# The inverse W transform of a 2-D Fourier convolution on Trainium2: one float32 matmul per tile, or three float32r passes on split operands, in all groups

## The chip, the cores and the metric

The kernel runs on one core of one Trainium2 chip. The metric is the device time of one execution in microseconds (us); less is better. TensorE (PE) multiplies matrices into PSUM, its weight loads are listed apart (PEld); VectorE (DVE), ScalarE (ACT) and GpSimd (POOL) work element by element; SyncE (SP) issues nearly all DMAs. The engines run their own instruction queues in order and meet by semaphores.

## What is computed

The input x is a float32 image of 256 x 256 pixels and 768 channels. The reference takes a real 2-D Fourier transform over the pixels, applies a two-layer complex perceptron per frequency (eight blocks of 96 channels), shrinks the result softly, transforms back and adds x.

```
xf = jnp.fft.rfft2(x, axes=(1, 2), norm='ortho').reshape(B, H, W // 2 + 1, nb, bs)
o1 = relu(compl_mul_add_act(xs, w1, b1))
o2 = softshrink(compl_mul_add_act(o1, w2, b2), 0.01)
out = jnp.fft.irfft2(xc, s=(H, W), axes=(1, 2), norm='ortho') + x
```

## The kernel before

Each Fourier transform is a multiplication with a constant matrix, first along W, then along H; on the way back along H, then along W. The work goes by eight groups of 96 channels. The spectrum between the W and H stages lies in DRAM (`s1_scratch`, `s2_scratch`).

- **Before the groups**, the forward W transform of 34 units runs alone (`fwd_alone`).
- **The walk** has 1032 steps, 129 (`KX`) for each group; a step treats one column of frequencies. In one step n PE multiplies, in this order: the forward H transform (`forward_h`, L462, float32, 4 matmuls), the first perceptron layer (`layer1`, L477 to L483, float32r), the inverse H transform (`inverse_h`, L509, three float32r passes), one tile of the forward W transform of the *next* group (`fwd_tile`, L538 or L541), one tile of the inverse W transform of the *group before* (`inv_tile`, L567 or L571), and the second layer (`layer2`, L496 and L497, float32). Group 0 (the first) has no inverse tile, group 7 no forward one.
- **After the groups**, the inverse W transform of the last 32 units runs alone (`inv_alone`, L567; `ALONE` = 224 is its first unit).

One unit of the W transforms has four tiles, so one tile for each step; there are 32 units (`GUNITS`) in a group. A tile is a matmul of 128 x 384. Two of the four tiles of each group's first unit are done in two pieces, of 96 and 288 columns (`lone`).

A tile of the inverse W transform is done in one of two ways, by the number j of its unit:

```
def inv_split(j):
    return INV_SPLIT <= j.first < ALONE
...
if not split:
    mm = nc.tensor.matmul(bank[:, cols], iw[:, rows, o], vmov[:, j.slot, form, o, cols],
                          start=True, stop=True)
    continue
for p, (data, part) in enumerate(((vmov_hi, 0), (vmov_hi, 1), (vmov_lo, 0))):
    mm = nc.tensor.matmul(bank[:, cols], iw_parts[:, part, rows, o], data[:, tile % 2, cols],
                          start=p == 0, stop=p == 2)
```

In the split way, ACT rounds the operand into `vmov_hi` (L643) and DVE subtracts to get the rest, `vmov_lo` (L823). Both are written at the end of the step before the tile's own, and the PE waits for `inv_lo_done`. PE's float32 matmul appears in the trace as two MATMUL instructions, a float32r one as one. `INV_SPLIT` is 192 before, so the units 192 to 223 are split, which are those worked on in group 7.

The order of each engine is that of the program. On DVE a step has `with_input` (L837, writes `sout`), `shrunk` (L858), `spec_lo` (L864), `shr_lo` (L871), and on some steps the folding of the forward tiles `wmov` (L807), the unfolding of the inverse ones `vw` (L882, L883), or the output rows `yt` (L895). On ACT a step has `above` (L653), `spec_hi` (L660), `shr_hi` (L668), `hid` (L675), `wout` (L620) and every second step `vev` (L628). POOL folds the input (`hf` L718 and L719, `pf` L744) and unfolds along H (`vp` L961 to L963). SP reloads a slot of `vmov` (`load_vmov`, L379) when the unit two before has been read: by the matmul (`inv_mm`) where it is not split, by the subtraction (`inv_lo_done`) where it is.

Of the kernel before, what the change touches and what calls it, by code (L numbers as in the profile page):

```python
# [64 lines left out]
GUNITS = QUAD // ROWS  # L65
# [8 lines left out]
BESIDE = GUNITS + LEAD  # L74
ALONE = WUNITS - GUNITS
FWD_WHOLE = 2 * GUNITS
INV_SPLIT = ALONE - GUNITS
SIN_SLOTS = 8


# [84 lines left out]
def spectral_conv(nc, x, w1, b1, w2, b2, fwd_w, inv_w, fwd_h, inv_h, out):  # L165
# [3 lines left out]
    with ExitStack() as ctx:  # L169
# [112 lines left out]
        def inv_split(j):  # L282
            return INV_SPLIT <= j.first < ALONE

# [45 lines left out]
        def _(sp):  # L330
# [48 lines left out]
            def load_vmov(j):  # L379
# [7 lines left out]
                if j.first >= 2:  # L387

                    if inv_split(j - 2):
                        sp.wait_ge(inv_lo_done, j.count(4, -4 - 4 * INV_SPLIT))  # L390
                    else:
# [56 lines left out]
        def _(pe):  # L448
# [96 lines left out]
            def inv_tile(j, tile):  # L545
# [10 lines left out]
                else:  # L556
                    if split:
                        pe.wait_ge(inv_lo_done, j.count(4, tile + 1 - 4 * INV_SPLIT))
                    if o:
# [54 lines left out]
        def _(act):  # L614
# [22 lines left out]
            def split_inv(j, tile):  # L637

                if tile == 0:
                    act.wait_ge(v_in[j.slot], j.uses(1, 2))  # L640
                if j.first > INV_SPLIT or tile >= 2:
                    act.wait_ge(inv_mm, j.count(4, tile - 1))
# [107 lines left out]
        def _(dve):  # L750
# [69 lines left out]
            def split_inv(j, tile):  # L820

                dve.wait_ge(inv_hi_done, j.count(4, tile + 1 - 4 * INV_SPLIT))
                nc.vector.tensor_tensor(vmov_lo[:, tile % 2], vmov[:, j.slot, tile // 2, tile % 2],  # L823
# [227 lines left out]
```

## Time and profile before

| | |
|---|---|
| median of 3 runs | 5832.29 us (5831.99 to 5832.59) |
| the profiled execution's own time | 5829.62 us |
| its span, first to last instruction | 5827.8 us |
| PE, PEld busy | 5692.6 us (98%), 4955.0 us (85%) |
| DVE, ACT, POOL busy | 72%, 53%, 56% of the span |
| mean DMA rate | 209 GB/s |

The profile is of one execution. Matmuls are pipelined and their recorded ends are modelled, so the durations of neighbours overlap; what a matmul costs in a full queue is read from the start of one to the start of the next. The time of one step is read from the first L462 of a step to the first L462 of the next.

### The profile page before, as it was taken

What the parts mean: (1) busy time and instruction counts of PE and PEld (TensorE: products, weight loads), DVE (VectorE), ACT (ScalarE), POOL (GpSimd) and SP (SyncE); (2) the same over time, 40 slices, a digit from 0 to 9 for tenths busy, and PEclk for the clock granted to TensorE, in tenths of its full rate; (3) what the DMA queues carried; (4) which work ended last, traced back from release to release, by engine and by line L of the source; (5) the groups of instructions that cost most, each with busy time, mean ns of one, the idle gap of its engine ahead of it and who ended that gap; (6) DMA issues with size and microseconds to landing.
All of it is one profiled execution on the core that took longest, in us unless ns stands there. A gap on an engine that the chain in (4) does not pass through costs nothing.

```text
span 5827.8 us, 114234 instructions
## 1 busy us (share of the span) xinstructions
PE 5692.6 (98%) x33586; PEld 4955.0 (85%) x33586; DVE 4196.2 (72%) x6652; ACT 3115.8 (53%) x5913; POOL 3246.1 (56%) x2632
## 2 busy tenths in 40 slices
PE   8999999999999999999999999999999999999975
PEld 4799998888888888888888888888888888999942
DVE  7777767777777777777777777777777776788865
ACT  3566655555555555555555555555555555566621
POOL 4444446666666666666666666666666664222245
PEclk9999999999999999999999999999999999999987
DMA  9755557777777777777777777777777776555577
GB/s 269 231 173 173 169 170 219 220 215 216 216 217 215 227 214 213 225 219 213 222 214 216 216 227 214 214 224 217 213 221 207 224 219 195 170 168 166 170 203 211
DMA packets 1922372, 1215.86 MB, mean 209 GB/s; under 512 B 1131570, under 2 KB 1921570, under 8 KB 1922084
## 3 DMA queue, kind: packets, MB, share of 16 engines
q1 hardware_dynamic: 1850244, 1185.62, 68.6%
q10 hardware_dynamic: 71840, 26.75, 1.7%
q8 instruction: 139, 2.28, 0.2%
q14 instruction: 149, 1.22, 0.1%
HBM read 608.06 MB, written 603.98 MB: 208 GB/s over the span
## 4 chain that ended last, share of the span: by engine, by line
PE 95%; issue 2%; POOL 1%; DVE 1%; DVEq 0%; POOLq 0%; DMA 0%; SPq 0%; ACT 0%; ACTq 0%
PE h_bank L462 15%; PE l_bank L497 12%; PE l_bank L496 12%; PE fwd_bank L541 9%; PE inv_bank L567 9%; PE l_bank L477 8%; PE l_bank L479 6%; PE l_bank L481 6%; PE ih_even L509 5%; PE ih_odd L509 5%; PE l_bank L483 4%; PE h_bank L534 1%; PE inv_bank L571 1%; PE fwd_bank L538 1%; PE fwd_bank L534 1%
## 5 line engine op out<-in xcount | busy, mean ns | idle before, releaser
L744 POOL TENSOR_TENSOR pf<-hf 128x384 f32<-128x384 f32 x856 | 870.7, 1048 | 1304.6 <-DVE wmov L807 1304.6
L653 ACT ACTIVATE above<-l_bank,minus2l 128x384 f32<-128x384 f32 x1032 | 599.8, 581 | 1035.2 <-PE l_bank L497 1035.2
L858 DVE SCALAR_TENSOR_TENSOR shrunk<-l_bank,above 128x384 f32<-128x384 f32 x1032 | 573.4, 556 | 802.3 <-ACT above L653 802.0
L462 PE MATMUL h_bank<-fh,sin 128*96 128x128 f32 x8256 | 1069.8, 272 | 2.7 <-DMA sin<-s_scratch 2.7
L462 PEld LDWEIGHTS h_bank<-fh,sin 128*96 128x96 f32 x8256 | 1010.1, 162 | 4.0 <-issue 3.3
L496 PE MATMUL l_bank<-m,hid 97*128 97x192 f32 x4128 | 1009.3, 325 | 0.3 <-DVE shrunk L858 0.3
L497 PE MATMUL l_bank<-m,hid 96*128 96x192 f32 x4128 | 1007.9, 325 | 0.0
L961 POOL TENSOR_TENSOR vp<-vw 128x768 f32<-128x768 f32 x232 | 434.6, 1873 | 994.1 <-DVE vw L883 994.1
L496 PEld LDWEIGHTS l_bank<-m,hid 97*128 97x128 f32 x4128 | 752.5, 190 | 208.0 <-issue 0.6
L864 DVE TENSOR_TENSOR spec_lo<-h_bank,spec_hi 96x512 fp32r<-96x512 f32 x1032 | 708.5, 687 | 301.2 <-ACT spec_hi L660 297.8
L718 POOL TENSOR_TENSOR hf<-xt 128x384 f32<-128x384 f32 x476 | 827.7, 1739 | 149.8 <-DVE wmov L744 94.5
L477 PE MATMUL l_bank<-spec_hi,m 96*96 96x512 f32 x2064 | 898.6, 435 | 0.6 <-DVE spec_lo L864 0.6
L675 ACT ACTIVATE hid<-l_bank 96x512 f32<-96x512 f32 x1032 | 613.0, 594 | 397.9 <-PE l_bank L483 397.7
L660 ACT ACTIVATE spec_hi<-h_bank 96x512 fp32r<-96x512 f32 x1032 | 613.5, 594 | 301.7 <-PE h_bank L462 301.7
L620 ACT ACTIVATE wout<-fwd_bank 128x384 f32<-128x384 f32 x922 | 452.9, 491 | 582.3 <-PE fwd_bank L541 450.6
L871 DVE TENSOR_TENSOR shr_lo<-shrunk,shr_hi 128x384 fp32r<-128x384 f32 x1032 | 755.0, 732 | 1.8 <-ACT shr_hi L668 1.8
L497 PEld LDWEIGHTS l_bank<-m,hid 96*128 96x128 f32 x4128 | 726.3, 189 | 0.0
L567 PE MATMUL inv_bank<-vmov,iw 128*128 128x384 f32 (+2 forms) x1592 | 644.5, 488 | 12.9 <-DMA vmov<-s_scratch 11.8
L541 PE MATMUL fwd_bank<-wmov,fw 128*128 128x384 f32 (+1 forms) x1560 | 620.6, 480 | 0.0
L481 PE MATMUL l_bank<-spec_hi,m 97*96 97x256 f32 x2064 | 579.9, 281 | 0.0
L479 PE MATMUL l_bank<-spec_hi,m 97*96 97x256 f32 x2064 | 579.2, 281 | 0.0
L668 ACT ACTIVATE shr_hi<-shrunk 128x384 fp32r<-128x384 f32 x1032 | 530.4, 514 | 10.1 <-DVE shrunk L858 8.0
(109 smaller groups left out, 9436.0 us busy)
## 6 DMA issues: line engine op xcount, KB each, us to landing
sin<-s_scratch SPq DMA_DIRECT2D x1032, 192.0 KB, 3.5
s_scratch<-wout SPq DMA_DIRECT2D x512, 384.0 KB, 3.4
vmov<-s_scratch SPq DMA_DIRECT2D x512, 384.0 KB, 3.9
s_scratch<-sout SPq DMA_DIRECT2D x1016, 192.0 KB, 2.8
xt<-in_x SPq DMA_DIRECT2D x1008, 192.0 KB, 3.2
out_dram<-yt SPq DMA_DIRECT2D x874, 192.0 KB, 4.2
out_dram<-yt ACTq DMA_DIRECT2D x134, 192.0 KB, 2.4
xt<-in_x SPq DMA_DIRECT2D x32, 96.0 KB, 3.0
```

What stands on the lines that cost most here:

```text
L462: mm = nc.tensor.matmul(bank, sin[:, slot, b, tile, e], fh[:, e, matrix], start=True, stop=True)
L477: nc.tensor.matmul(both, m1[0:BLOCK, part, blk, 0], data[0:BLOCK, s], start=p == 0, stop=False)
L479: nc.tensor.matmul(both[:, 0:SIDE], m1[0:rows, part, blk, 1], data[0:rows, s, 1], start=False, stop=False)
L481: nc.tensor.matmul(both[:, SIDE:], m1[0:rows, part, blk, 2], data[0:rows, s, 0], start=False, stop=False)
L496: nc.tensor.matmul(bank, hid[:, s, 0, ky], m2[:, blk, 1:3], start=True, stop=False)
L497: mm = nc.tensor.matmul(bank, hid[0:BLOCK, s, 1, ky], m2[0:BLOCK, blk, 0:2], start=False, stop=True)
L541: mm = nc.tensor.matmul(bank[:, cols], fw[:, rows, o], wmov[:, k.slot, o, form, cols], start=True, stop=True)
L567: mm = nc.tensor.matmul(bank[:, cols], iw[:, rows, o], vmov[:, j.slot, form, o, cols], start=True, stop=True)
L718: vec.tensor_tensor(hf[:, pair, 0], xt[:, k.slot, pair, 0], xt[:, k.slot, pair, 1], ALU.add)
L744: last = vec.tensor_tensor(to[:, form, :, :, e].rearrange("p v r c -> p r v c"), hf[:, 0, e], hf[:, 1, e, ::-1], alu)
L864: nc.vector.tensor_tensor(spec_lo[:, n % 2].rearrange("p t y -> p (t y)"), h_bank[b][0:BLOCK, :], spec_hi[0:BLOCK, n % 2].rearrange("p t y ...
L871: nc.vector.tensor_tensor(shr_lo[:, v.slot, :, blk], shrunk[:, (n - 3) % 2], shr_hi[:, v.slot, :, blk].bitcast(F32), ALU.subtract).then_in ...
```

## The change

`INV_SPLIT` becomes 0: the inverse W transform takes the split way in the units 0 to 223 and not only in 192 to 223. The units from 224 on, after the groups, stay float32, and so does the forward W transform except where it was split before (units 34 to 63, in group 0).

```diff
 FWD_WHOLE = 2 * GUNITS
-INV_SPLIT = ALONE - GUNITS
+INV_SPLIT = 0
 SIN_SLOTS = 8
```

On TensorE, in the middle of a group with both W transforms, the names are the output and what it reads; `x2` is two in a row. One step before, from its forward W tile to the next step's H transform:

```order
L541 MATMUL fwd_bank<-wmov,fw 128x384
L567 MATMUL inv_bank<-vmov,iw 128x384
L496 MATMUL l_bank<-m,hid 128x192
L497 MATMUL l_bank<-m,hid 128x192
L496 MATMUL l_bank<-m,hid 128x192
L497 MATMUL l_bank<-m,hid 128x192
L462 MATMUL h_bank<-fh,sin 96x128 x4
```

The same place in the changed kernel:

```order
L541 MATMUL fwd_bank<-wmov,fw 128x384
L571 MATMUL inv_bank<-vmov_hi,iw_parts 128x384 x2
L571 MATMUL inv_bank<-vmov_lo,iw_parts 128x384
L496 MATMUL l_bank<-m,hid 128x192
L497 MATMUL l_bank<-m,hid 128x192
L496 MATMUL l_bank<-m,hid 128x192
L497 MATMUL l_bank<-m,hid 128x192
L462 MATMUL h_bank<-fh,sin 96x128 x4
```

The one L567 is replaced by three L571 in its place; nothing else moves on PE.

On VectorE, the same stretch of a group, from the fold of one step over the next step to its output rows. Before:

```order
L807 TENSOR_TENSOR wmov<-pf 128x768
...
L882 TENSOR_TENSOR vw<-vev,inv_bank 128x384
L883 TENSOR_TENSOR vw<-vev,inv_bank 128x384
L837 SCALAR_TENSOR_TENSOR sout<-sin,share,ih_odd 128x4x96
L858 SCALAR_TENSOR_TENSOR shrunk<-l_bank,above 128x384
...
L864 TENSOR_TENSOR spec_lo<-h_bank,spec_hi 96x512
L871 TENSOR_TENSOR shr_lo<-shrunk,shr_hi 128x2x192
...
L895 TENSOR_TENSOR yt<-vp 128x2x384 x2
L837 SCALAR_TENSOR_TENSOR sout<-sin,share,ih_even 128x4x96
```

In the changed kernel:

```order
L807 TENSOR_TENSOR wmov<-pf 128x768
...
L882 TENSOR_TENSOR vw<-vev,inv_bank 128x384
L883 TENSOR_TENSOR vw<-vev,inv_bank 128x384
...
L823 TENSOR_TENSOR vmov_lo<-vmov,vmov_hi 128x384
L837 SCALAR_TENSOR_TENSOR sout<-sin,share,ih_odd 128x4x96
...
L858 SCALAR_TENSOR_TENSOR shrunk<-l_bank,above 128x384
...
L864 TENSOR_TENSOR spec_lo<-h_bank,spec_hi 96x512
L871 TENSOR_TENSOR shr_lo<-shrunk,shr_hi 128x2x192
...
L895 TENSOR_TENSOR yt<-vp 128x2x384 x2
...
L823 TENSOR_TENSOR vmov_lo<-vmov,vmov_hi 128x384
L837 SCALAR_TENSOR_TENSOR sout<-sin,share,ih_even 128x4x96
```

Each step gets one `vmov_lo` at its end, ahead of `sout` and `shrunk` of the next step. ScalarE gets one `vmov_hi` (L643) at the end of each step, behind `wout` or `vev`.

## Rows read from the trace of the kernel before

**Rows 1.** The page: busy time of each engine, and the chain that ended last
```profile
PE 5692.6 (98%) x33586; PEld 4955.0 (85%) x33586; DVE 4196.2 (72%) x6652; ACT 3115.8 (53%) x5913; POOL 3246.1 (56%) x2632
PE 95%; issue 2%; POOL 1%; DVE 1%; DVEq 0%; POOLq 0%; DMA 0%; SPq 0%; ACT 0%; ACTq 0%
```

**Rows 2.** Four steps, group 4, group 7: busy us by engine, clock, DMA share, GB/s
```profile
3000.00:3021.63 21.63, 21.63 (x130) 18.76 (x129) 15.40 (x24) 11.70 (x22) 13.82 (x12) 1.00 0.76 220
5200.00:5218.60 18.60, 18.60 (x126) 17.84 (x125) 14.98 (x27) 11.35 (x23) 4.34 (x3) 1.00 0.57 169
```

**Rows 3.** Timeline of PE, one step of group 4: start, duration, instruction
```profile
3005.58 1.04 PE L462 MATMUL h_bank<-fh,sin 128*96 128x128 f32 x8
3006.37 0.48 PE L477 MATMUL l_bank<-spec_hi,m 96*96 96x512 f32 x1
3006.69 0.28 PE L479 MATMUL l_bank<-spec_hi,m 97*96 97x256 f32 x1
...
3008.39 0.81 PE L541 MATMUL fwd_bank<-wmov,fw 128*128 128x384 f32 x2
3009.03 0.81 PE L567 MATMUL inv_bank<-vmov,iw 128*128 128x384 f32 x2
3009.68 0.49 PE L496 MATMUL l_bank<-m,hid 97*128 97x192 f32 x2
...
3010.98 0.27 PE L462 MATMUL h_bank<-fh,sin 128*96 128x128 f32 x1
```

**Rows 4.** Timeline of PE in group 7: a split inverse tile, and what follows
```profile
5203.06 0.51 PE L571 MATMUL inv_bank<-vmov_hi,iw_parts 128*128 128x384 f32 x2
5203.40 0.33 PE L571 MATMUL inv_bank<-vmov_lo,iw_parts 128*128 128x384 f32 x1
5203.58 0.49 PE L496 MATMUL l_bank<-m,hid 97*128 97x192 f32 x2
```

**Rows 5.** Timeline of PE, starts of steps in group 7 with one W tile
```profile
4966.40 1.04 PE L462 MATMUL h_bank<-fh,sin 128*96 128x128 f32 x8
4971.16 1.04 PE L462 MATMUL h_bank<-fh,sin 128*96 128x128 f32 x8
4975.94 1.04 PE L462 MATMUL h_bank<-fh,sin 128*96 128x128 f32 x8
...
5022.96 1.04 PE L462 MATMUL h_bank<-fh,sin 128*96 128x128 f32 x8
5027.62 1.04 PE L462 MATMUL h_bank<-fh,sin 128*96 128x128 f32 x8
5032.49 1.04 PE L462 MATMUL h_bank<-fh,sin 128*96 128x128 f32 x8
```

**Rows 6.** Timeline of PE, starts around a step of group 3 with two-piece inverse tile
```profile
2254.91 1.04 PE L462 MATMUL h_bank<-fh,sin 128*96 128x128 f32 x8
2260.37 1.04 PE L462 MATMUL h_bank<-fh,sin 128*96 128x128 f32 x8
```

**Rows 7.** Groups by shape, whole span: the unsplit inverse tiles in inv_bank
```profile
L567 PE MATMUL inv_bank<-vmov,iw 128*128 128x384 f32 x1544 | 634.0, 493 | 12.9 <-DMA vmov<-s_scratch 11.8 <-DVE vw L883 1.2
```

**Rows 8.** The chain that ended last, pieces in order of time, group 4
```profile
2908.94 0.88 PE h_bank L462 x8
```

**Rows 9.** Groups by shape: vmov_hi whole span; vmov_lo in 5040 to 5500
```profile
L643 ACT ACTIVATE vmov_hi<-vmov 128x384 fp32r<-128x384 f32 x128 | 65.3, 513 | 0.0
L823 DVE TENSOR_TENSOR vmov_lo<-vmov,vmov_hi 128x384 fp32r<-128x384 f32 x99 | 54.8, 554 | 27.1 <-ACT vmov_hi L643 27.1
```

**Rows 10.** Line 871 from 900 to 4900: shortest, median and longest in ns
```profile
L871 DVE TENSOR_TENSOR shr_lo<-shrunk,shr_hi x741: 543/636/1140, 902.3 to 4898.2; 128x384 fp32r<-128x384 f32 x186
```

**Rows 11.** Waits from 900 to 4900 us: total, times, longest
```profile
DVE shrunk L858 <- ACT above L653: 743.7, 719, 2.7
```

**Rows 12.** Timeline of DVE and of ACT, steps of group 4
```profile
3006.39 0.56 DVE L858 SCALAR_TENSOR_TENSOR shrunk<-l_bank,above 128x384 f32<-128x384 f32 x1 [0.31 <-ACT above L653]
...
3000.37 0.58 ACT L653 ACTIVATE above<-l_bank,minus2l 128x384 f32<-128x384 f32 x1 [0.82 <-PE l_bank L497]
```

## The prediction

> **What bounds the kernel now.** I read the page first: PE is busy for 98% of the span, and 95% of the chain that ended last is PE work, with 1% for each of POOL and DVE [rows 1]. Busy time alone proves little for PE, since the durations of neighbours overlap, so I then read windows of exactly four steps. In group 4, with both W transforms, PE has no idle time in 21.63 us; DVE is busy for 15.40, ACT for 11.70, POOL for 13.82, and the granted clock is 1.00, the 2.4 GHz level [rows 2]. The timeline of PE gives the step: from one H transform to the next 3010.98 - 3005.58 = 5.40 us, each matmul starting where its predecessor in the queue lets it [rows 3]. So in the walk a microsecond taken from PE's queue is a microsecond off the time, as long as nobody else becomes late. The stage after the groups isn't touched.
>
> **What a tile costs on PE.** The trace of before holds both ways of doing a tile. In float32 the pair of instructions takes 3009.68 - 3009.03 = 0.65 us from its start to the start of the next matmul; the forward tile before it, of the same shape, takes 0.64 [rows 3]. Split, the three passes take 5203.58 - 5203.06 = 0.52 us [rows 4]. That is 0.12 to 0.13 less. The steps of group 7 say the same from outside: its first ten have one float32 inverse tile and take 4.76 to 4.78 us, the later ones have one split tile and take 5027.62 - 5022.96 = 4.66 [rows 5], so 0.10 to 0.12 less. I take 0.115, between the two readings.
>
> One thing rows 4 don't have: there the split tile follows the float32r passes of the inverse H transform, while in groups 1 to 6 it will follow a float32 tile. The one such passage in the trace is from the H transform (float32) to layer 1. L477 starts 0.79 us after the first L462, and the next matmul 0.32 us later [rows 3]. A pass of 512 columns at 2.4 GHz is 0.21, so it looks like 0.1 us lost. But the chain charges 0.88 us to the eight L462 [rows 8]; then L477 really has 1.11 - 0.88 = 0.23 us, and the passage is free: the record of L477 merely begins early. I take it as free, and keep the 0.1 as a rival's price.
>
> The Trainium skill ("FP8 and Floating Point Precision", TensorE Precision Notes) says that true FP32 makes four passes through the array. Four passes against three, 384 columns each at 2.4 GHz, would be an estimate of 0.64 to 0.48, a saving of 0.16 us a tile and a time near 5711. The trace agrees with the 0.64 (0.65 measured) but has 0.52 for the three, so the measured price stands.
>
> **How many tiles.** The page's group for L567 in `inv_bank` counts 1544 instructions of full shape [rows 7]. Of these 32 belong to the stage after the groups (one tile of each second unit there, 16 tiles), which leaves 1512, or 756 tiles. Beside them are two two-piece tiles in each of six groups, 12 tiles, which become six passes each. In float32 such a step takes 2260.37 - 2254.91 = 5.46 us, 0.06 more than a plain one [rows 6, 3]; split it takes 5032.49 - 5027.62 = 4.87, 0.21 more than a plain one [rows 5]. So these 12 gain 0.115 + 0.06 and lose 0.21: 0.035 us worse each, 0.4 us in all.
>
> **The sum.** 756 x 0.115 = 86.9, less 0.4, is 86.5 us. The profiled execution took 5829.6 us (its span 5827.8), so it becomes 5743.1. The runs' median is 2.7 us above the profiled time, so the forecast for the runs is 5746. A new step with both tiles is 5.40 - 0.115 = 5.29 us.
>
> **What is added to the other engines, and why it costs nothing.** Each of 768 steps gets one `vmov_hi` on ACT, 513 ns, and one `vmov_lo` on DVE, 554 ns where POOL is mostly idle [rows 9]. POOL is busy 13.82 of 21.63 us in group 4 against 4.34 of 18.60 in group 7 [rows 2], and a DVE instruction of the same form, `shr_lo`, takes 543 ns at the shortest, 636 in the middle and 1140 at the longest in these groups [rows 10]. I take 0.64 for `vmov_lo`, with the ends 0.55 and 1.14.
> - DVE over four steps: 15.40 + 4 x 0.64 = 18.0 us (17.6 to 20.0) of a new cycle of 4 x 5.29 = 21.2. It fits even at the upper end. DVE is unevenly loaded: three steps of four hold `wmov` and `vw`, or `yt`. Before, `shrunk` still waited for ACT in 719 of some 741 steps, 1.03 us on average [rows 11], and 0.31 behind a full step [rows 12]. Three full steps in a row now push it back by 3 x (0.64 - 0.31 + 0.11) = 1.3 us, and the light step gives that back. What waits for `shrunk` is layer 2 on PE: it starts 3009.68 - 3005.58 = 4.10 us into the step, and `shrunk` ends 3006.39 + 0.56 - 3005.58 = 1.37 into it [rows 3, 12]. That is 2.7 us of cover. If it were gone, every further microsecond of DVE would be one of PE. The other users are later still: `vmov_lo` itself is wanted 3009.03 - 3005.58 = 3.45 us into the next step [rows 3], `vw` too, `spec_lo` in the next step. What is queued behind `vmov_lo` on DVE is `sout`, for which the inverse H transform waits a step later.
> - ACT: 11.70 + 4 x 0.513 = 13.8 of 21.2 us. `vmov_hi` stands before `above` of the next step, where ACT sat idle for 0.82 us even in a step with `vev` [rows 12]; 0.51 fits. If it didn't, `above` and then `shrunk` would be late, with the same 2.7 us of cover.
> - POOL: if it must stand still for each `vmov_lo`, 13.82 + 4 x 0.55 = 16.0 of 21.2 us.
> - SP and DMA: the slot of `vmov` is handed back by the subtraction, a step before the matmul would do it, so its two DMAs can only start earlier. No DMA is added; the busy share of 0.76 in group 4 [rows 2] becomes 0.76 x 5.40 / 5.29 = 0.78.
> - Group 7 has run with the same additions since before: PE 18.60 of 18.60 us busy, DVE 14.98 [rows 2].
>
> **Rivals.**
> 1. *The passage from float32 to float32r isn't free.* If L477's 0.32 instead of 0.23 us is real time [rows 3], each full tile loses 0.09 of its 0.115, and the time is 5832.3 - 756 x 0.025 + 0.4 = 5814. Anything between is possible. Against it stands the chain's 0.88 us [rows 8]. The Trainium skill ("TensorE: Matmul & The Clock Gate", The mechanism) says that a weight load overlaps a matmul in flight only when it targets other rows of the array. With its 107 ns for a load of 128 columns, a float32 pair would be an estimate of 0.85 and three passes 0.80, a saving of 0.05 a tile, and 5794. The trace has 0.65 and 0.52 and disagrees with both. Chance 7% for this rival, the page's rule included.
> 2. *DVE's uneven load makes PE wait in part of the steps.* With `vmov_lo` at 1.14 us in three full steps, `shrunk` falls back by 3 x (1.14 - 0.31 + 0.11) = 2.8 us, against a cover of 2.7. Then 0.1 to 0.3 us per four steps are lost, 192 times, 19 to 58 us, and the time is 5765 to 5804. For it: 1.14 does occur. Against it: the middle is 0.64, and waits such as that for `spec_hi` shrink when DVE is late. Chance 5%.
> 3. *DVE becomes the bound, and the kernel is slower.* The place is DVE's queue in groups 1 to 6. It decides where `vmov_lo` costs (21.63 - 15.40) / 4 = 1.56 us a step. That happens if each one waits out a whole POOL instruction, 13.82 / 12 = 1.15 us on average [rows 2], before its own 0.55: 1.70 us. Then four steps take 15.40 + 6.80 = 22.2 us, 0.14 more a step than before, and the time is 5832 + 768 x 0.14 = 5940. Against it: `shr_lo` meets the same POOL work and its longest is 1.14. The Trainium skill ("SBUF — State Buffer", SBUF: two separate sides) calls the port pair of DVE and GpSimd an exclusive lock that a DVE instruction with two SBUF inputs and a GpSimd one take in turn. By that rule this rival is the thing to fear; the spread of `shr_lo` agrees with a lock, its middle with one that seldom costs. Chance 2%.
>
> **How the numbers follow.** The forecast, PE bound with 0.10 to 0.13 us saved a tile, gives 5832.3 - 98 to 5832.3 - 76, so 5734 to 5757, and has 86%. The range must hold 8 in 10; I take 5731 to 5768, which adds 3 us at the low end, since starts are rounded to 0.01 us (0.004 us a tile), and at the high end the beginning of rivals 1 and 2, where little steps at the groups' starts would land too. A measurement here tells about 0.2%, 12 us, from no change. Faster by more: all of the forecast and of rival 2, and most of rival 1, 95%. Within: the far end of rival 1, 2%. Slower: rival 3 and what a rival 1 beyond its price would do, 3%.
>
> **What would show it.** Right: four steps in group 4 take 21.2 us with PE busy throughout; L571 to the next L496 is 0.52 us in groups 1 to 6; the span from the start of group 1 to the end of group 6 is some 83 us shorter; the waits name no DVE line before PE. Wrong: more than 0.55 us from the first L571 to L496 in groups 1 to 6 (rival 1); PE waiting for `shrunk`, `vmov_lo` or `shr_lo` (rivals 2 and 3); `vmov_lo` above 1.1 us on average (rival 3).

## The result and the profile after

The changed kernel takes 5749.7 us (median of 4 runs, 5749.3 to 5750.2) against 5832.1 us before: 82.4 us less, a ratio of 0.9859 with a 95% interval of 0.9842 to 0.9876. The forecast was 5746, with a range of 5731 to 5768.

The page of the changed kernel has PE and DVE both high; its first two rows answer to [rows 1], the other three are groups of part 5 (count, then busy us and mean ns, then idle time before them).

```profile
PE 5616.4 (98%) x34366; PEld 5062.2 (88%) x34366; DVE 4941.4 (86%) x7420; ACT 3409.2 (59%) x6681; POOL 3342.6 (58%) x2632
PE 93%; DVE 2%; issue 2%; POOL 1%; DMA 0%; DVEq 0%; POOLq 0%; ACT 0%; SPq 0%; ACTq 0%
...
L823 DVE TENSOR_TENSOR vmov_lo<-vmov,vmov_hi 128x384 fp32r<-128x384 f32 x896 | 813.4, 908 | 278.9 <-ACT vmov_hi L643 278.7
...
L668 ACT ACTIVATE shr_hi<-shrunk 128x384 fp32r<-128x384 f32 x1032 | 539.2, 522 | 675.1 <-DVE shrunk L858 669.0
...
L895 DVE TENSOR_TENSOR yt<-vp 128x768 f32<-128x768 f32 x480 | 721.4, 1541 | 50.6 <-POOL vp L963 47.0
```

PE is still 93% of the chain, but DVE has risen from 72% to 86% of the span and from 1% to 2% of the chain. `vmov_lo` is not alone in that: `yt`, which the change doesn't touch, goes from 965 ns on average to 1541. `shr_lo` goes the other way, from 732 to 610.

The window of four steps in group 4, to be laid beside [rows 2] (PE, PEld, DVE, ACT, POOL, clock, DMA share, GB/s):

```profile
3000.00:3021.10 21.10, 21.10 (x134) 19.20 (x133) 19.57 (x29) 13.03 (x26) 14.30 (x12) 1.00 0.76 224
```

The forecast for these columns was DVE 18.0, ACT 13.8, POOL up to 16.0, share 0.78. DVE is the one that missed: 19.57 of 21.10, near the upper end of 20.0.

PE's timeline of one step of group 4, as [rows 3]:

```profile
3003.45 1.04 PE L462 MATMUL h_bank<-fh,sin 128*96 128x128 f32 x8
...
3006.25 0.81 PE L541 MATMUL fwd_bank<-wmov,fw 128*128 128x384 f32 x2
3006.60 0.81 PE L571 MATMUL inv_bank<-vmov_hi,iw_parts 128*128 128x384 f32 x2
3007.24 0.33 PE L571 MATMUL inv_bank<-vmov_lo,iw_parts 128*128 128x384 f32 x1
3007.41 0.55 PE L496 MATMUL l_bank<-m,hid 97*128 97x192 f32 x2
3007.80 0.49 PE L497 MATMUL l_bank<-m,hid 96*128 96x192 f32 x2
...
3008.78 1.04 PE L462 MATMUL h_bank<-fh,sin 128*96 128x128 f32 x8
```

From the start of the forward tile to L496 it is 3007.41 - 3006.25 = 1.16 us, against 3009.68 - 3008.39 = 1.29 before [rows 3]: 0.13 saved, and no extra cost where float32 is followed by float32r. The record of the first L571 begins 0.35 us after L541, before the forward tile's two instructions can be through; as with L477, the start is recorded early and the sum is right. But the step is 3008.78 - 3003.45 = 5.33 us and not 5.40 - 0.13 = 5.27: L496 takes 0.39 us to the next instead of 0.33. DVE tells why.

The timeline of DVE around it, and of POOL under it (`x2` is two instructions merged into one row):

```profile
3001.53 3.44 DVE L895 TENSOR_TENSOR yt<-vp 128x768 f32<-128x768 f32 x2
3004.90 1.37 DVE L823 TENSOR_TENSOR vmov_lo<-vmov,vmov_hi 128x384 fp32r<-128x384 f32 x1
3006.18 0.60 DVE L837 SCALAR_TENSOR_TENSOR sout<-sin,share,ih_even 128x384 f32<-128x384 f32 x1
3006.71 0.55 DVE L858 SCALAR_TENSOR_TENSOR shrunk<-l_bank,above 128x384 f32<-128x384 f32 x1
...
3010.12 0.55 DVE L823 TENSOR_TENSOR vmov_lo<-vmov,vmov_hi 128x384 fp32r<-128x384 f32 x1
...
3013.99 1.05 DVE L823 TENSOR_TENSOR vmov_lo<-vmov,vmov_hi 128x384 fp32r<-128x384 f32 x1 [1.18 <-ACT vmov_hi L643]
```

```profile
3002.45 1.71 POOL L719 TENSOR_TENSOR hf<-xt 128x384 f32<-128x384 f32 x1
3004.12 1.73 POOL L718 TENSOR_TENSOR hf<-xt 128x384 f32<-128x384 f32 x1
3005.81 1.32 POOL L719 TENSOR_TENSOR hf<-xt 128x384 f32<-128x384 f32 x1
3010.28 2.10 POOL L961 TENSOR_TENSOR vp<-vw 128x768 f32<-128x768 f32 x1 [3.16 <-DVE vw L883]
```

While POOL works through `hf`, the two `yt` take 3.44 us and `vmov_lo` 1.37; where POOL was idle, just before 3010.28, `vmov_lo` takes 0.55. `shrunk` ends at 3007.26, 3.81 us into the step, against 1.37 us before. It is needed at 3007.41. The cover of 2.7 us that the prediction counted is used up to the last 0.15 us. The last row of DVE shows a second loss: in the light step, where DVE should catch up, it stands still 1.18 us for `vmov_hi`.

That the late `shrunk` is what holds L496 can be read from all 128 such steps of group 4. In 26 of them the first L496 takes 0.35 to 0.40 us to the next, and in each of these `shrunk` had ended at most 0.20 us before it began. In the other 102 `shrunk` had ended 0.35 us before or more, and L496 takes 0.33 us.

The waits from 850 to 4850 us, which answer to [rows 11]:

```profile
ACT shr_hi L668 <- DVE shrunk L858: 664.6, 644, 2.8
...
ACT above L653 <- PE l_bank L497: 332.9, 636, 1.1
DVE vmov_lo L823 <- ACT vmov_hi L643: 240.4, 191, 2.3
...
PE l_bank L496 <- DVE shrunk L858: 1.3, 5, 0.3
```

The row of DVE waiting for `above` (743.7 us before) is gone, and ACT now waits for `shrunk`. The direct waits of PE are small: 1.3 us for `shrunk`, and 1.8 us of its weight loads for `vmov_lo`, each in 5 places. A loss such as that of the 0.55 above is not listed as idle time but lies in a stretched record. So the loss has to be measured on starts, which is done next.

### The profile page after: what moved, and what is told of

It reads as the page before. It is cut to its first block, busy times and chain, and to the rows that moved or that the text cites. A ratio compares the mean times of both kernels' runs of the same rounds, so it can differ in the third digit from the quotient of the medians.

```text
span 5748.4 us, 119078 instructions
## 1 busy us (share of the span) xinstructions
PE 5616.4 (98%) x34366; PEld 5062.2 (88%) x34366; DVE 4941.4 (86%) x7420; ACT 3409.2 (59%) x6681; POOL 3342.6 (58%) x2632
## 3 DMA queue, kind: packets, MB, share of 16 engines
q14 instruction: 157, 1.29, 0.1%
## 4 chain that ended last, share of the span: by engine, by line
PE 93%; DVE 2%; issue 2%; POOL 1%; DMA 0%; DVEq 0%; POOLq 0%; ACT 0%; SPq 0%; ACTq 0%
PE h_bank L462 15%; PE l_bank L496 12%; PE l_bank L497 12%; PE fwd_bank L541 9%; PE l_bank L477 8%; PE inv_bank L571 8%; PE l_bank L479 6%; PE l_bank L481 6%; PE ih_even L509 5%; PE ih_odd L509 5%; PE l_bank L483 4%; PE h_bank L534 1%; PE fwd_bank L538 1%; PE fwd_bank L534 1%; PE inv_bank L534 1%
## 5 line engine op out<-in xcount | busy, mean ns | idle before, releaser
L744 POOL TENSOR_TENSOR pf<-hf 128x384 f32<-128x384 f32 x856 | 927.7, 1114 | 1027.7 <-DVE wmov L807 1027.7
L961 POOL TENSOR_TENSOR vp<-vw 128x768 f32<-128x768 f32 x232 | 477.6, 2058 | 1101.0 <-DVE vw L883 1101.0
L823 DVE TENSOR_TENSOR vmov_lo<-vmov,vmov_hi 128x384 fp32r<-128x384 f32 x896 | 813.4, 908 | 278.9 <-ACT vmov_hi L643 278.7
L496 PE MATMUL l_bank<-m,hid 97*128 97x192 f32 x4128 | 1011.7, 326 | 2.0 <-DVE shrunk L858 1.6
L477 PE MATMUL l_bank<-spec_hi,m 96*96 96x512 f32 x2064 | 897.0, 435 | 0.0
L895 DVE TENSOR_TENSOR yt<-vp 128x768 f32<-128x768 f32 x480 | 721.4, 1541 | 50.6 <-POOL vp L963 47.0
L496 PEld LDWEIGHTS l_bank<-m,hid 97*128 97x128 f32 x4128 | 731.4, 189 | 18.0 <-issue 6.0
L718 POOL TENSOR_TENSOR hf<-xt 128x384 f32<-128x384 f32 x476 | 637.6, 1339 | 149.8 <-DVE wmov L744 94.9
L571 PE MATMUL inv_bank<-vmov_hi,iw_parts 128*128 128x384 f32 (+2 forms) x1820 | 682.6, 456 | 10.1 <-DVE vmov_lo L823 10.1
L719 POOL TENSOR_TENSOR hf<-xt 128x384 f32<-128x384 f32 x476 | 691.7, 1453 | 0.0
L871 DVE TENSOR_TENSOR shr_lo<-shrunk,shr_hi 128x384 fp32r<-128x384 f32 x1032 | 630.0, 610 | 1.8 <-ACT shr_hi L668 1.8
L541 PE MATMUL fwd_bank<-wmov,fw 128*128 128x384 f32 (+1 forms) x1560 | 621.0, 481 | 0.0
```

The lines of the kernel that those rows point to most:

```text
L477: nc.tensor.matmul(both, m1[0:BLOCK, part, blk, 0], data[0:BLOCK, s], start=p == 0, stop=False)
L496: nc.tensor.matmul(bank, hid[:, s, 0, ky], m2[:, blk, 1:3], start=True, stop=False)
L541: mm = nc.tensor.matmul(bank[:, cols], fw[:, rows, o], wmov[:, k.slot, o, form, cols], start=True, stop=True)
L718: vec.tensor_tensor(hf[:, pair, 0], xt[:, k.slot, pair, 0], xt[:, k.slot, pair, 1], ALU.add)
L719: vec.tensor_tensor(hf[:, pair, 1], xt[:, k.slot, pair, 0], xt[:, k.slot, pair, 1], ALU.subtract).then_inc(hfold_done[pair], 1)
L744: last = vec.tensor_tensor(to[:, form, :, :, e].rearrange("p v r c -> p r v c"), hf[:, 0, e], hf[:, 1, e, ::-1], alu)
```

## The experiments

The first four runs share one chip, on which the kernel before takes 5831.4 us, and the last three another, on which it takes 5831.7; each ratio is against the kernel before on the same chip.

**PE's part alone.** Behind the first two tiles, ACT and DVE write 8 of the 384 columns of the split operands, in all groups.

```diff
+                w = slice(0, PAIR) if j.first == 0 and tile < 2 and j.reg is None else slice(0, 8)
-                nc.scalar.activation(vmov_hi[:, tile % 2], vmov[:, j.slot, tile // 2, tile % 2],
+                nc.scalar.activation(vmov_hi[:, tile % 2, w], vmov[:, j.slot, tile // 2, tile % 2, w],
...
-                nc.vector.tensor_tensor(vmov_lo[:, tile % 2], vmov[:, j.slot, tile // 2, tile % 2],
+                nc.vector.tensor_tensor(vmov_lo[:, tile % 2, w], vmov[:, j.slot, tile // 2, tile % 2, w],
```

> The changed kernel, but the operands of the split tiles are not made: from the third tile on, ACT and DVE write 8 of the 384 columns of vmov_hi and vmov_lo, with the same semaphores, and PE multiplies what else lies there. PE's queue is that of the changed kernel. Theory A (PE's three passes are worth 0.134 us a tile, and the changed kernel loses some 18 us of it again where PE waits for a late DVE): every full step of groups 1 to 6 takes 5.27 us, and the time is 5832 - 756 x 0.134 = 5731. Theory B (the passes are worth what the sum said, 0.11 to 0.12, and no DVE delay reaches PE): the time stays at 5750.

Measured: 5736.2 us, ratio 0.9836 (0.9819 to 0.9852). The first starts of groups 3, 4 and 5 on PE give the lengths of groups 3 and 4 in the three kernels: before, changed, and PE's part alone.

```profile
2185.89 1.04 PE L462 MATMUL h_bank<-fh,sin 128*96 128x128 f32 x8
...
2882.39 1.04 PE L462 MATMUL h_bank<-fh,sin 128*96 128x128 f32 x8
...
3578.83 1.04 PE L462 MATMUL h_bank<-fh,sin 128*96 128x128 f32 x8
```

```profile
2161.31 1.04 PE L462 MATMUL h_bank<-fh,sin 128*96 128x128 f32 x8
...
2844.97 1.04 PE L462 MATMUL h_bank<-fh,sin 128*96 128x128 f32 x8
2849.62 1.04 PE L462 MATMUL h_bank<-fh,sin 128*96 128x128 f32 x8
2855.38 1.04 PE L462 MATMUL h_bank<-fh,sin 128*96 128x128 f32 x8
...
3527.27 1.04 PE L462 MATMUL h_bank<-fh,sin 128*96 128x128 f32 x8
```

```profile
2157.36 1.04 PE L462 MATMUL h_bank<-fh,sin 128*96 128x128 f32 x8
...
2840.40 1.04 PE L462 MATMUL h_bank<-fh,sin 128*96 128x128 f32 x8
2845.05 1.04 PE L462 MATMUL h_bank<-fh,sin 128*96 128x128 f32 x8
2850.33 1.04 PE L462 MATMUL h_bank<-fh,sin 128*96 128x128 f32 x8
...
3520.11 1.04 PE L462 MATMUL h_bank<-fh,sin 128*96 128x128 f32 x8
```

Group 3 takes 696.50, 683.66 and 683.04 us, group 4 takes 696.44, 682.30 and 679.71. So PE's passes alone are worth 13.5 us in group 3 and 16.7 in group 4, for 128 tiles each (two of them in two pieces): 0.105 and 0.131 us a tile, 0.118 on average. The prediction took 0.115. The changed kernel gets 12.8 and 14.1 of it. Groups 1 to 6 together, from the first start of group 1 to that of group 7, take (us):

| kernel | groups 1 to 6 | less than before |
|---|---|---|
| before | 4966.40 - 799.23 = 4167.2 | |
| changed | 4887.73 - 801.14 = 4086.6 | 80.6 |
| PE's part alone | 4877.52 - 799.82 = 4077.7 | 89.5 |
| `vmov_hi` earlier (below) | 4880.96 - 799.76 = 4081.2 | 86.0 |
| little work on POOL (below) | 4878.03 - 800.33 = 4077.7 | 89.5 |

So PE's passes are worth 89.5 us, and the changed kernel loses 8.9 of them. Theory A is right that PE loses time to the other engines, 0.6 us in group 3 and 2.6 in group 4, but was wrong in pricing every tile at 0.134: undisturbed full steps take 5.27 us in group 4, but 5.30 in group 3. Between the medians the difference is larger, 5749.7 - 5736.2 = 13.5 us, but not all of it is the loss. The spans of the two traces differ by 14.0 us: 8.9 in groups 1 to 6, 1.3 before them, and 3.8 behind the start of group 7, where this run also leaves out operands that the kernel before makes. From there to the end it takes 5734.4 - 4877.5 = 856.9 us, the changed kernel 860.7 and the kernel before 861.4; why leaving them out shortens the end is not shown. Theory B falls: taking the work from ACT and DVE gives time back in groups 2 to 6.

**The other engines' part alone.**

```diff
+                    if j.first < ALONE - GUNITS:
+                        mm = nc.tensor.matmul(bank[:, cols], iw[:, rows, o], vmov[:, j.slot, form, o, cols],
+                                              start=True, stop=True)
+                        continue
```

SP gives a slot of `vmov` back by `inv_mm` again in these units.

> The other half alone: vmov_hi and vmov_lo are made in all groups as in the changed kernel and PE waits for them, but in the units 0 to 191 PE multiplies the unsplit operand in float32, as before. Theory A: DVE is as loaded as in the changed kernel, but the step is 0.13 us longer, so its lag stays below the cover or just reaches it: 5832 to 5840. Theory B: 5832, and shrunk is never the last thing that layer 2 waits for in either theory's easy steps. Over 5850 would say that the added work costs by itself, step length or not.

Measured: 5831.6 us, ratio 1.0001 (0.9991 to 1.0011). The 768 pairs of `vmov_hi` and `vmov_lo` cost nothing when the step is 5.40 us long. One of its waits from 900 to 4800 us (lines stand four further down in this run):

```profile
ACT shr_hi L672 <- DVE shrunk L862: 425.6, 416, 2.8
```

DVE is late here too, but in 416 steps and not in some 640, and it doesn't reach PE. So the added work costs PE only together with the step that is 0.13 us shorter. Both theories allowed this result, so by itself it doesn't separate them; it rules out a cost of the added work as such.

**vmov_lo later in DVE's queue.**

```diff
                                                    ALU.min, ALU.add).then_inc(shrunk_done, 1)
+                j, tile = inverse_at(n, u.reg)
+                if j and inv_split(j):
+                    split_inv(j, tile)
                 if n < STEPS:
...
-                    j, tile = inverse_at(n, at.reg, late=0)
-                    if j and inv_split(j):
-                        split_inv(j, tile)
```

> The changed kernel with DVE's vmov_lo moved from the end of the step before to just behind shrunk in the tile's own step, so that shrunk comes about 1 us earlier and vmov_lo about 1.2 us later; same instructions, same result. Theory A: PE no longer waits for shrunk, steps of 5.27 us, about 5735, faster than the changed kernel by some 15 us. Theory B: no difference, 5750. If vmov_lo then comes too late for its own tile (it has to end 3.4 us into the step), the loss moves there and the time is 5750 or more.

Measured: 5798.1 us, ratio 0.9943 (0.9927 to 0.9960): 48 us slower than the changed kernel. The last clause of the expectation came true. Its waits from 900 to 4800 us, and one tile of its PE timeline:

```profile
PEld inv_bank L571 <- issue: 82.5, 120, 0.9
...
PEld inv_bank L571 <- DVE vmov_lo L823: 64.7, 201, 1.3
```

```profile
3009.35 0.61 PE L571 MATMUL inv_bank<-vmov_hi,iw_parts 128*128 128x384 f32 x2 [0.24 <-DVE vmov_lo L823]
```

No row of PE waiting for `shrunk` is left, but PE now waits 201 times for `vmov_lo` before its weight load. The order relieved one deadline and missed another. Theory A's number, 5735, was wrong, since it looked at one deadline alone.

**The subtraction twice.**

```diff
+                nc.vector.tensor_tensor(vmov_pad[:, tile % 2], vmov[:, j.slot, tile // 2, tile % 2],
+                                        vmov_hi[:, tile % 2].bitcast(F32), ALU.subtract)
                 nc.vector.tensor_tensor(vmov_lo[:, tile % 2], vmov[:, j.slot, tile // 2, tile % 2],
```

> The changed kernel with the subtraction done twice for each split tile, once into an unused buffer. Theory A: DVE has almost nothing left, so a second subtraction of 0.55 to 1.04 us a step makes DVE the bound in groups 1 to 6: 0.25 us or more a step, 5940 or above. Theory B: DVE's cover of 2.7 us and its idle fifth take it, at most 5765.

Measured: 6409.8 us, ratio 1.0993 (1.0975 to 1.1011). One window from 900 to 4800 us, columns as in [rows 2]:

```profile
900.00:4800.00 3900.00, 3553.00 (x20933) 3092.95 (x20932) 3742.90 (x5082) 1975.15 (x4108) 2298.43 (x1748) 0.98 0.65 191
```

DVE is busy for 96% and PE for 91%. Over the changed kernel it costs 660 us, at most 0.86 us for each of 768 steps, since group 7 doubles its subtractions too. The two subtractions take 796 and 1304 ns in group 4 (from 3000 to 3540 us), 1.06 us more than the one of the changed kernel. So the first `vmov_lo` of a step cost PE 8.9 / 768 = 0.01 us, the second most of what it added to DVE. Theory A's 5940 or above holds, Theory B's 5765 falls. The changed kernel stands just before the point from which DVE sets the time.

**The changed kernel again**, as the measure for the last two runs, on their chip.

> The changed kernel once more, unaltered, as the measure for the next runs on the same chip: 5750.

Measured: 5750.3 us, ratio 0.9860 (0.9845 to 0.9876).

**vmov_hi earlier in ACT's queue.**

```diff
+                    j, tile = inverse_at(n, at.reg, late=0)
+                    if j and inv_split(j):
+                        split_inv(j, tile)
                     k, tile = forward_at(n, at.reg)
                     if k and k.first < WUNITS:
                         fwd_out_tile(k, tile)
...
-                    j, tile = inverse_at(n, at.reg, late=0)
-                    if j and inv_split(j):
-                        split_inv(j, tile)
```

> The changed kernel with ACT's vmov_hi issued ahead of wout and vev of the same step instead of behind them; same instructions, same result. Theory A (PE's remaining loss comes from a late DVE, and part of DVE's lateness is the time in which it stands still for vmov_hi in the one light step of four): DVE gets vmov_hi about 0.9 us earlier there, catches up, and PE gets back most of the 13 us between the changed kernel and the run with PE's part alone: 5738 to 5743. Theory C (DVE is late only because its instructions are stretched against POOL): within 2 us of 5750.

Measured: 5742.5 us (5741.3 to 5743.4), ratio 0.9847 (0.9834 to 0.9861), 7.8 us less than the changed kernel on the same chip, whose runs lie between 5748.8 and 5750.8. It does the same work and is the fastest kernel here that does all of it. Its waits from 900 to 4800 us:

```profile
DVE shrunk L858 <- ACT above L653: 101.5, 180, 1.4
...
DVE vmov_lo L823 <- ACT vmov_hi L643: 58.2, 170, 0.6
```

The wait of DVE for `vmov_hi` falls to 58.2 us, from 227.6 in the same stretch of the run before it, and in 180 steps DVE is early again and waits for `above`. Of the 7.8 us, 5.4 lie in groups 1 to 6, by the table above. Theory C (only the stretching by POOL makes DVE late, so the order gives nothing) falls.

**Little work on POOL.**

```diff
+            c = slice(0, 8) if k.first >= 3 * GUNITS else slice(0, GC)
+            top, low = xt[:, k.slot, pair, 0, :, :, c], xt[:, k.slot, pair, 1, :, :, c]
...
+                    w = slice(0, 8) if GUNITS <= j.first < ALONE - GUNITS else slice(0, GC)
```

> The changed kernel with most of POOL's work left out: from the forward unit 96 and for the inverse units 32 to 191 POOL folds and unfolds 8 of 96 channels, with the same semaphores; the rest of those channels is not computed. Groups 2 to 6 then run with POOL nearly idle. Theory A: vmov_lo falls from 1.04 us to 0.55 and yt from 1.75 to 0.95, DVE is never late, and groups 2 to 6 are as short as with PE's part alone, so the time is about 5740 (group 1 keeps its POOL work). Theory D (DVE's stretch comes from something else than POOL, such as PE's or ACT's reads or DMA): vmov_lo stays near 1.0 us and the time at 5750.

Measured: 5739.3 us, ratio 0.9841 (0.9826 to 0.9856). Two of its groups of instructions from 3000 to 3540 us, and the starts that bound its group 4 (lines from the added ones on stand up to three further down):

```profile
L826 DVE TENSOR_TENSOR vmov_lo<-vmov,vmov_hi 128x384 fp32r<-128x384 f32 x102 | 58.5, 573 | 72.8 <-ACT vmov_hi L643 72.8
...
L898 DVE TENSOR_TENSOR yt<-vp 128x768 f32<-128x768 f32 x50 | 45.4, 948 | 0.0
```

```profile
2840.91 1.04 PE L462 MATMUL h_bank<-fh,sin 128*96 128x128 f32 x8
...
3520.62 1.04 PE L462 MATMUL h_bank<-fh,sin 128*96 128x128 f32 x8
```

In the changed kernel the same two rows read:

```profile
L823 DVE TENSOR_TENSOR vmov_lo<-vmov,vmov_hi 128x384 fp32r<-128x384 f32 x102 | 105.7, 1036 | 29.4 <-ACT vmov_hi L643 29.4
L895 DVE TENSOR_TENSOR yt<-vp 128x768 f32<-128x768 f32 x52 | 89.2, 1754 | 0.0
```

With POOL nearly idle `vmov_lo` takes 573 ns and `yt` 948, and group 4 takes 3520.62 - 2840.91 = 679.71 us, to the last digit what it takes with PE's part alone, and the six groups together take the same 4077.7. That shows two things: DVE's stretch comes from POOL, and DVE's lateness is the whole of what PE loses in groups 1 to 6. Theory D falls. The run is still 3.1 us longer than that with PE's part alone; 2.8 us of this lie behind the start of group 7.

## Why the prediction was right, and where it was off

- **The number.** The forecast of 5746 was missed by only 3.7 us, partly by luck: two misses of opposite sign stand behind it. PE's passes gave 89.5 us where the sum has 86.5, and DVE, put at nothing, took 8.9 back. The rest lies outside groups 1 to 6 and in the spread of single runs: the two spans differ by 79.4 us, the medians by 82.4. Its sign of being right, "some 83 us" for groups 1 to 6, doesn't fit its own sum, which has all 86.5 there; measured are 80.6.
- **PE bounds, and a tile gives what its start-to-start times say.** Right. Taken 0.115 us, measured 0.118 on average with PE's part alone. The reading from both sides, tiles and whole steps, bracketed it.
- **The passage from float32 to float32r is free.** Right: 1.16 us from L541 to L496 in place of 1.29. Rival 1 falls, and with it the Trainium skill's rule on weight loads ("TensorE: Matmul & The Clock Gate", The mechanism) that the prediction put beside it. The prediction's sign for rival 1, more than 0.55 us from the first L571 to L496, was badly chosen: by the records it is 3007.41 - 3006.60 = 0.81, since the first L571 is recorded early. The chain's 0.88 us was the better witness than the distance of two recorded starts. The three passes take 0.52 us, and not the 0.48 of the estimate.
- **DVE costs nothing.** Here the prediction was off, though by little. The step is "I take 0.64 for `vmov_lo`, with the ends 0.55 and 1.14": it measured 1.04 on average in group 4, and 0.92 to 1.04 by group in groups 1 to 6. I took the middle of `shr_lo`, an instruction of the same form but at another place in the step, often when POOL was idle. And I left the other DVE instructions at their old lengths, while `yt` went from 0.95 to 1.75. `shr_lo` in turn fell from 0.77 to 0.59, from 3000 to 3540 us. The sum of 18.0 us became 19.57, which is what 15.40 + 4 x 1.04 gives by `vmov_lo` alone; the lag of 1.3 us became 2.4. The sign "the waits name no DVE line before PE" failed too, in 10 places.
- **"The light step gives that back."** Only in part. ACT's `vmov_hi` came too late there, and DVE waited 1.18 us for it. The prediction looked at whether `vmov_hi` fits into ACT's idle time, and not at when DVE wants it. The run with `vmov_hi` first shows its worth: 7.8 us between the medians.
- **Rival 2** described what happened, with the right place and deadline, but at a smaller size: 0.6 and 2.6 us in groups 3 and 4 and 8.9 us in all, not 19 to 58. It came together with the forecast and didn't replace it. Part of it lies at the groups' starts: in group 4 the second step takes 5.28 us with PE's part alone, and 5.76 in the changed kernel, where the next H transform starts at 2855.38. In group 1 the changed kernel loses nothing: 677.84 us, as with PE's part alone.
- **Rival 3** was far in size for this change, but not in kind. One more subtraction a step and the kernel is 10% slower than before. The prediction's threshold was 1.56 us a step for what is added; one subtraction of 1.04 us stays below it, two with 2.10 us together are above it. By the threshold the 2.10 us would cost 0.54 us a step over the kernel before; measured is (6409.8 - 5831.4) / 768 = 0.75, so it was a little too comfortable. The Trainium skill ("SBUF — State Buffer", SBUF: two separate sides) has the DVE and GpSimd port pair as an exclusive lock against DVE instructions with two SBUF inputs. The little-work run agrees: `vmov_lo` and `yt`, which have two such inputs, shrink to 573 and 948 ns, and `spec_lo`, which reads PSUM, was never stretched: 687 ns before, 674 in the changed kernel, from 3000 to 3540 us.
- **SP, DMA, ACT and POOL as covers.** Right: a share of 0.76, ACT 13.03 us, POOL 14.30 us of the four steps.

What stays open is why a tile seems to give 0.131 us in group 4 and 0.105 in group 3. The two groups took the same time before, and PE's part alone shows the difference without any wait of PE, so it isn't DVE. The trace says where it lies: not in the tile, since from L541 to L496 both groups take 1.17 us on average in that run, but in layer 1, whose instructions the change leaves alone. From the first L477 to the first L509 a step of group 3 takes 1.51 us there on average and one of group 4 1.48; in the kernel before both take 1.49. No run here separates the causes.

## What to carry to other kernels

Price an instruction that you add to an engine by what it costs beside its neighbours at that very place in the step, and reckon that the neighbours change too: here the added instruction was longer than its kind elsewhere in the step, one neighbour nearly doubled and another shrank. Work that is hidden has a deadline for each of its consumers; moving it later to relieve one deadline broke another, while giving it its input sooner helped. When PE has next to no idle time in the profile and may still lose some, compare the lengths of whole groups with a run that leaves the suspected work out. Compare the same stage in both: between the medians of the whole kernels the loss read 13.5 us, and in the stage itself it was 8.9.

## What the runs showed of the hardware

- PE can lose time to a semaphore that comes late without a listed wait: L496 recorded 0.55 us and 0.39 to the next in place of 0.49 and 0.33, while only 1.3 us in 5 waits was put down to `shrunk` in 4000 us. In group 4, L496 was stretched in the 26 steps in which `shrunk` had ended at most 0.20 us before it.
- With POOL at work, two `yt` of DVE take 3.44 us in place of 1.82 before, each about the length of one POOL instruction (1.71 to 1.73 us). They met before the change too, but then POOL's `hf` was the one held up: it takes 2.95 us where others take 1.00, while the two `yt` run at full pace.

```profile
3018.90 2.95 POOL L718 TENSOR_TENSOR hf<-xt 128x384 f32<-128x384 f32 x1
...
3019.16 1.82 DVE L895 TENSOR_TENSOR yt<-vp 128x768 f32<-128x768 f32 x2
```

In the changed kernel both are long, each `yt` and each `hf` between 3002 and 3005 us. What decides which of the two engines is held up, no run here shows. The shorter step isn't needed for it: the run of the other engines' part alone has a `yt` of 1718 ns on average too (from 3000 to 3540 us).
